# Expert layer two with standing weights, and expert weights read per tile from HBM

## The chip, the cores and the metric

The kernel runs on one core of one Trainium2 chip. The metric is the device time of one execution in microseconds, the median over runs. The core has five engines that run side by side and meet at semaphores: TensorE (PE; its weight loads are PEld), VectorE (DVE), ScalarE (ACT), GpSimd (POOL) and SyncE (SP, which here issues loads). Sixteen DMA engines move data between HBM and on-chip memory.

## The reference

The input `x` is 2 x 2048 tokens of width 128. The block is: layer norm and modulation, a gated linear recurrence along the tokens, a gated residual, a second layer norm and modulation, and a mixture of 8 experts of which each token takes its best 2:

```python
logits = silu(h @ rw1 + rb1) @ rw2 + rb2        # 128 -> 512 -> 8
k_logits, k_index = top_k(logits, 2); k_prob = softmax(k_logits)
for e in range(8):
    we = sum(where(k_index == e, k_prob, 0))
    out += we * (silu(h @ w1[e] + b1[e]) @ w2[e] + b2[e])   # 128 -> 512 -> 128
x = x + gb * out
```

Everything is float32.

## The kernel before, in words

The kernel works in 8 groups of 512 tokens for the recurrence and the router; each engine follows an order written out by hand (`PLAN`). The router gives each of the 8192 pairs of token and choice a place in `sorted_rows`, a table in HBM with a region per expert. GpSimd scatters the rows there (`dispatch`, L398 to L406); a row is the 128 values, the probability and the destination index. VectorE makes two tables from the counts: `tab_row[s]`, where tile `s` begins, and `tab_e[s]`, its expert (L716, L717). SyncE fills the end of each region with padding rows (L313 to L317). Before all this, at the start, it has read all expert weights into `w1_s` and `w2_s` (L299 to L302), behind the loads of `x`.

The expert loop then runs over `TILES` = 39 tiles of 256 rows. All engines do it with `expert_steps`: the first four steps unrolled, a hardware loop with four steps to a round, the last steps unrolled. A tile `s` passes through these hands:

- SyncE, `load` (L322): reads the table, waits until slot `u` of the ring of four (`xr`) is taken (`s_taken`), and loads the 256 rows.
- TensorE, `turn_x` (L875): two transposes into `bank[u % 2]`.
- VectorE, `prepare` (L720): copies them to `xT`, waits until the scatters of the tile that had the slot four tiles ago have landed (`s_sc[u]`, L730), copies the probabilities (`prob_t`) and destinations (`dest_t`) out of the slot, and copies layer one's weights and biases of this expert into `w1_t`.
- TensorE, `layer1` (L883): four products with the weights standing and 256 activation columns moving; in float32 each is two instructions, so 8 per tile.
- ScalarE, `hidden` (L491): four Silu activations with the bias, into `hsT`.
- TensorE, `layer2` (L893): for each half of 128 rows, four products with the activations standing and 128 columns of `w2_s` moving, and one product of three ones with `b2_s` (the bias, split into three bfloat16 parts), which adds the bias.
- VectorE, `scale_y` (L735): for each half, the result times the probability, into `yo`, with two buffers.
- GpSimd (L412 to L417): for each half, an indirect scatter into `expert_out`.

The order within a step is fixed by program order. TensorE at step `s`: `turn_x(s+1)`, `layer1(s)`, `layer2(s-1)`. VectorE at step `s`: `prepare(s+1)`, `scale_y(s-1)`. After the loop SyncE waits for all scatters, loads both choices' results, VectorE sums, gates and adds `x`, and ScalarE's queue stores.

Of the kernel before, what the change touches and what calls it, by code (L numbers as in the profile page):

```python
# [5 lines left out]
ALU = mybir.AluOpType  # L6
# [3 lines left out]
BF16 = mybir.dt.bfloat16  # L10
# [9 lines left out]
def adaln_block(nc, x, a_param, w_in, w_a, rw1, rb1, rw2, rb2, w1, b1, w2, b2, c, wmod, out):  # L20
# [22 lines left out]
    WE = HID + HC  # L43
# [8 lines left out]
    with ExitStack() as ctx:  # L52
# [18 lines left out]
        w1_s = sb("w1_s", [P, NE * WE])  # L71
        w2_s = sb("w2_s", [P, NE * HC * D])
        wmod_s = sb("wmod_s", [P, 6 * D])

        NSM = B + 1 + HC + NE * HC
# [5 lines left out]
        b1_c = smallT[:, B + 1 + HC:NSM].rearrange("p (e h) -> p e h", h=HC)  # L81
# [13 lines left out]
        ones_bf = sb("ones_bf", [P, P], BF16)  # L95
# [3 lines left out]
        b2_in = sb("b2_in", [P, NE * D // P])  # L99
        b2_r = sb("b2_r", [P, 2, NE * D // P])  # L100
        b2_p = sb("b2_p", [P, 3, NE * D // P], BF16)
        b2_s = sb("b2_s", [3, NE * D], BF16)
# [61 lines left out]
        yo = in_tx(2 * HALVES * D).rearrange("p (r n d) -> p r n d", r=2, n=HALVES)  # L164
        xT = h2T[:, :, 0:SL]
        prob_t = sb("prob_t", [P, U, HALVES, 1])
        dest_t = sb("dest_t", [P, U, HALVES, 1], I32)
        w1_t = sb("w1_t", [P, 2, WE])

# [5 lines left out]
        def sems(*names):  # L175
# [4 lines left out]
        s_small, s_wmod, s_wc, s_rw, s_w1, s_w2, s_b2in, s_b2s = sems(  # L180
            "s_small", "s_wmod", "s_wc", "s_rw", "s_w1", "s_w2", "s_b2in", "s_b2s")
# [4 lines left out]
        s_modc, s_modb, s_modok, s_softp, s_modrow, s_b2p, s_dve = sems(  # L186
            "s_modc", "s_modb", "s_modok", "s_softp", "s_modrow", "s_b2p", "s_dve")
# [12 lines left out]
        s_txp, s_xT, s_w1t, s_l1, s_hs, s_l2, s_yo, s_fin = sems(  # L200
            "s_txp", "s_xT", "s_w1t", "s_l1", "s_hs", "s_l2", "s_yo", "s_fin")
# [6 lines left out]
        xr_i = xr.bitcast(I32)  # L208
# [79 lines left out]
        def _(sp):  # L288
# [7 lines left out]
            sp.dma_start(b2_in[:, :], b2.rearrange("e (q n) -> (e q) n", q=P // NE)).then_inc(s_b2in, 16)  # L296
# [14 lines left out]

# [30 lines left out]
        def _(pool):  # L342
# [30 lines left out]
            def constants(_):  # L373
# [4 lines left out]
                p.memset(ones_h[:, :], 1.0)  # L378
                p.memset(ones_bf[:, :], 1.0).then_inc(s_const, 1)
# [32 lines left out]
            for s in range(TILES):  # L412
                for n in range(HALVES):
                    pool.wait_ge(s_yo, HALVES * s + n + 1)
                    p.indirect_dma_start(  # L415
                        expert_out[:, :], bass.IndirectOffsetOnAxis(ap=dest_t[:, s % U, n, :], axis=0),
                        yo[:, s % 2, n, :], None, bounds_check=last_row, oob_is_err=False).then_inc(s_sc[s % U], 16)  # L417
# [3 lines left out]
        def _(act):  # L421
# [3 lines left out]
            act.dma_start(small[B + 1 + HC:NSM, :], b1.rearrange("e (h p) -> (e h) p", p=P)).then_inc(s_small, 16)  # L425
# [65 lines left out]
            def hidden(s, u):  # L491
                for q in range(2):
                    act.wait_ge(s_l1, 2 * s + q + 1)
                    if q == 0 and not (static(s) and s < 2):
                        act.wait_ge(s_l2, HALVES * (s - 1))
                    for h in (2 * q, 2 * q + 1):
                        ins = nc.scalar.activation(  # L497
                            hsT[:, u % 2, h, :], bank[2 + 2 * (u % 2) + q][:, (h % 2) * SL:(h % 2 + 1) * SL],
                            ACT.Silu, bias=w1_t[:, u % 2, HID + h:HID + h + 1])
                    ins.then_inc(s_hs, 1)  # L500

            expert_steps(act, hidden, TILES)
# [8 lines left out]
        def _(dve):  # L511
# [140 lines left out]
            def late(_):  # L652
# [20 lines left out]
                dve.wait_ge(s_b2in, 16)  # L673
                link(v.tensor_copy(b2_p[:, 0, :], b2_in[:, :]))
                link(v.tensor_tensor(b2_r[:, 0, :], b2_in[:, :], b2_p[:, 0, :], ALU.subtract))
                link(v.tensor_copy(b2_p[:, 1, :], b2_r[:, 0, :]))
                link(v.tensor_tensor(b2_r[:, 1, :], b2_r[:, 0, :], b2_p[:, 1, :], ALU.subtract))
                v.tensor_copy(b2_p[:, 2, :], b2_r[:, 1, :]).then_inc(s_b2p, 1)
                v.tensor_copy(w1_s[:, :].rearrange("p (e w) -> p e w", e=NE)[:, :, HID:WE], b1_c)
# [40 lines left out]
            def prepare(s, u, e):  # L720

                dve.wait_ge(s_txp, s + 1)
                if not (static(s) and s < 2):

                    dve.wait_ge(s_l1, 2 * (s - 1))
                    dve.wait_ge(s_hs, 2 * (s - 1))
                v.tensor_copy(xT[:, u % 2, :], bank[u % 2][:, 0:SL]).then_inc(s_xT, 1)  # L727
# [3 lines left out]
                v.tensor_copy(prob_t[:, u, :, :], xr[:, u, :, D:D + 1])  # L731
                v.tensor_copy(dest_t[:, u, :, :], xr_i[:, u, :, D + 1:D + 2]).then_inc(s_taken, 1)
# [212 lines left out]
```

## Time and profile before

| | us |
|---|---|
| median of 3 runs | 374.75 (374.09 to 375.31) |
| the profiled execution | 376.18 |
| its span, first to last instruction | 374.4 |
| expert loop (first row load issued to last scatter landed) | 170.5 to 350.4 |
| TensorE busy in the span | 289.7 (77%) |
| VectorE, ScalarE, GpSimd busy | 194.9, 132.9, 175.0 |
| mean granted TensorE clock | 0.862 |

The page gives each engine's busy time, the span in 40 slices, the DMA queues, the chain that ended last and the costliest groups of instructions. The trace behind it can be asked by stretch, by line and in order of time. Times count from the span's start. Matmuls are pipelined: their durations overlap, so the distance from start to start tells what one costs in a stream, and the duration tells when its result is there. A row of the windows gives the stretch, its length, each engine's busy time with its instruction count, the granted TensorE clock as a share of 2.4 GHz, the mean share of the DMA engines, and what they moved.

### The profile page before, as it was taken

How to read it: one execution, taken by the hardware profiler on the slowest of the kernel's cores; microseconds unless marked ns; L12 is line 12 of the kernel's file. 1: busy time of each engine (PE TensorE's matmuls, PEld its weight loads, DVE VectorE, ACT ScalarE, POOL GpSimd, SP SyncE). 2: the span in 40 equal slices, each digit the busy share in tenths (PEclk: the TensorE clock that was granted, in tenths of full speed). 3: DMA queues.
4: the chain of work that ended last, by engine and by line, in shares of the span. 5: the costliest groups of instructions: out<-in, count | busy, mean ns of one | idle time of the engine just before them, and what ended most of it. 6: DMA issues, size and time to landing. Idle time of an engine off the chain costs nothing.

```text
span 374.4 us, 6145 instructions
## 1 busy us (share of the span) xinstructions
PE 289.7 (77%) x1600; PEld 224.6 (60%) x1601; DVE 194.9 (52%) x791; ACT 132.9 (36%) x267; POOL 175.0 (47%) x189
## 2 busy tenths in 40 slices
PE   0298766999999896004999999999999999999100
PEld 0244333667666475003888888888888888888000
DVE  4968799876789433501343433333334333342286
ACT  1019998533344312000433444333334433333000
POOL 1803555148878777770244444444443444444200
PEclk9999695886888868555999999999999999999655
DMA  8960000001111111253212122221211122100497
GB/s 234 326 189 15 0 2 2 0 21 39 57 44 44 43 58 50 76 146 73 55 56 65 50 62 58 70 57 55 56 43 50 51 61 65 43 29 14 108 331 234
DMA packets 41635, 28.37 MB, mean 76 GB/s; under 512 B 5464, under 2 KB 38274, under 8 KB 41617
## 3 DMA queue, kind: packets, MB, share of 16 engines
q1 hardware_dynamic: 32498, 17.56, 17.2%
q0 software_dynamic: 4544, 8.47, 7.0%
q10 hardware_dynamic: 4574, 2.13, 1.9%
q8 instruction: 7, 0.11, 0.1%
q14 instruction: 12, 0.09, 0.1%
HBM read 16.39 MB, written 12.67 MB: 78 GB/s over the span
## 4 chain that ended last, share of the span: by engine, by line
PE 54%; DVE 13%; POOL 13%; issue 7%; ACT 5%; DMA 5%; SPq 1%; POOLq 0%; DVEq 0%
PE bank L900 20%; PE bank L888 19%; POOL sorted_rows L404 11%; PE bank L836 4%; PE bank L880 4%; PE bank L902 3%; PE bank L774 2%; DMA xs<-in_L_attn_x_dram 1%; DMA av<-expert_out 1%; DVE st L524 1%; DVE hT L592 1%; POOL rs L396 1%; DVE rows L606 1%; PE bank L848 1%; DVE rows L611 1%
## 5 line engine op out<-in xcount | busy, mean ns | idle before, releaser
L415 POOL DMA_INDIRECT expert_out<-tx,dest_t x78 | 76.8, 984 | 104.8 <-DVE tx L741 98.4
L497 ACT ACTIVATE tx<-bank,w_t 128x256 f32<-128x256 f32 x156 | 64.9, 470 | 129.7 <-PE bank L888 128.9
L900 PE MATMUL bank<-w_s,tx 128*128 x624 | 86.4, 281 | 0.0
L900 PEld LDWEIGHTS bank<-w_s,tx 128*128 128x128 f32 x624 | 78.6, 191 | 4.6
L404 POOL DMA_INDIRECT sorted_rows<-rows,sloti x64 | 64.4, 1007 | 27.3 <-issue 18.2
L888 PE MATMUL bank<-h2T,w_t 128*128 128x256 f32 x312 | 75.8, 387 | 0.0
L741 DVE TENSOR_SCALAR tx<-bank,prob_t 128x128 f32<-128x128 f32 x78 | 27.3, 351 | 80.4 <-PE bank L902 80.4
L888 PEld LDWEIGHTS bank<-h2T,w_t 128*128 128x128 f32 x312 | 57.5, 194 | 6.8 <-DVE w_t L733 0.3
L836 PE MATMUL bank<-h2T,rw_s 128*128 128x512 f32 x64 | 42.8, 831 | 0.8 <-ACT h2T L470 0.8
L727 DVE COPY h2T<-bank 128x256 f32<-128x256 f32 x39 | 16.5, 424 | 46.3 <-PE bank L880 36.1
L880 PE MATMUL bank<-ident,tx 128*128 128x128 f32 x78 | 17.7, 310 | 22.0 <-DMA tx<-sorted_rows 22.0
L836 PEld LDWEIGHTS bank<-h2T,rw_s 128*128 128x128 f32 x64 | 17.1, 281 | 20.9 <-issue 20.9
L880 PEld LDWEIGHTS bank<-ident,tx 128*128 128x128 f32 x78 | 8.2, 145 | 25.2 <-issue 21.9
L371 POOL TENSOR_SCALAR qv<-qv 128x512 f32<-128x512 f32 x8 | 12.3, 1551 | 18.0 <-ACT qv L457 18.0
L733 DVE COPY w_t<-w_s 128x516 f32 x39 | 19.5, 501 | 0.0
L481 ACT ACTIVATE qv<-bank,smallT 128x512 f32<-128x512 f32 x16 | 11.0, 687 | 24.0 <-PE bank L836 24.0
L848 PEld LDWEIGHTS bank<-rw_s,av 128*128 128x128 f32 x128 | 17.6, 224 | 0.8 <-ACT av L481 0.8
L848 PE MATMUL bank<-rw_s,av 128*128 128x8 f32 x128 | 17.8, 279 | 0.3 <-ACT av L481 0.3
L902 PE MATMUL bank<-b_s,ones_bf 3*128 x78 | 17.5, 225 | 0.0
L481 ACT ACTIVATE av<-bank,smallT 128x512 f32<-128x512 f32 x16 | 10.7, 688 | 19.1 <-PE bank L836 19.1
L396 POOL TENSOR_TENSOR rs<-ve,half_neg 128x4 f32<-128x4 f32 x8 | 9.8, 1222 | 16.3 <-DVE ve L529 16.3
L524 DVE BATCH_NORM_STATS2 st<-xs 128x6 f32<-128x128 f32 x64 | 13.9, 280 | 4.9 <-DMA xs<-in_L_attn_x_dram 4.6
(157 smaller groups left out, 320.1 us busy)
## 6 DMA issues: line engine op xcount, KB each, us to landing
tx<-sorted_rows SPq DMA_DIRECT2D x39, 130.0 KB, 2.2
w_s<-in_L_ffn_w_dram SPq DMA_DIRECT2D x16, 256.0 KB, 6.0
xs<-in_L_attn_x_dram SPq DMA_DIRECT2D x8, 256.0 KB, 5.0
av<-expert_out SPq DMA_DIRECT2D x8, 256.0 KB, 4.8
qv<-expert_out SPq DMA_DIRECT2D x8, 256.0 KB, 5.3
expert_out<-tx,dest_t POOLq DMA_INDIRECT x78, 2.2
sorted_rows<-padr SPq DMA_DIRECT2D x9, 130.0 KB, 3.3
sorted_rows<-rows,sloti POOLq DMA_INDIRECT x64, 2.4
```

Of the source, the lines that this page charges most:

```text
L404: p.indirect_dma_start(sorted_rows[:, :], bass.IndirectOffsetOnAxis(ap=sloti[:, k, t:t + 1], axis=0), rows[:, t, k, :], None).then_inc(s_d ...
L415: p.indirect_dma_start(expert_out[:, :], bass.IndirectOffsetOnAxis(ap=dest_t[:, s % U, n, :], axis=0), yo[:, s % 2, n, :], None, bounds_ch ...
L481: nc.scalar.activation(hr[g % 2][:, h, :], bank[2 + h][:, :], ACT.Silu, bias=rb1_s[:, h:h + 1]).then_inc(s_hr, 1)
L497: ins = nc.scalar.activation(hsT[:, u % 2, h, :], bank[2 + 2 * (u % 2) + q][:, (h % 2) * SL:(h % 2 + 1) * SL], ACT.Silu, bias=w1_t[:, u % ...
L733: v.tensor_copy(w1_t[:, u % 2, :], w1_s[:, bass.ds(e * WE, WE)]).then_inc(s_w1t, 1)
L741: v.tensor_scalar(yo[:, u % 2, n, :], bank[6 + n][:, 0:D], prob_t[:, u, n, :], None, ALU.mult).then_inc(s_yo, 1)
L836: t.matmul(bank[2 + h][:, :], rw1_s[:, h * P:(h + 1) * P], h2T[:, g % 2, :], start=True, stop=True).then_inc(s_rl1, 1)
L848: ins = t.matmul(bank[6][:, j * NE:(j + 1) * NE], hr[g % 2][:, h, j * P:(j + 1) * P], rw2_s[:, h, :], start=(h == 0), stop=(h == HC - 1))
L880: ins = t.transpose(bank[u % 2][:, n * P:(n + 1) * P], xr[:, u, n, 0:D], ident[:, :])
L888: ins = t.matmul(bank[2 + 2 * (u % 2) + h // 2][:, (h % 2) * SL:(h % 2 + 1) * SL], w1_t[:, u % 2, h * P:(h + 1) * P], xT[:, u % 2, :], sta ...
L900: t.matmul(o, hsT[:, u % 2, h, n * P:(n + 1) * P], w2_s[:, bass.ds(e * (HC * D) + h * D, D)], start=(h == 0), stop=False)
L902: t.matmul(o, ones_bf[0:3, :], b2_s[:, bass.ds(e * D, D)], start=False, stop=True).then_inc(s_l2, 1)
```

## The change

- `w1_s` and `w2_s` are gone. `w1_t` and `w2_t` are rings of four tiles' weights. SyncE reads `tab_e[s]` into a register and loads both weights of that expert from HBM for each tile (`weights`): for the first four tiles ahead of its wait for padding and dispatch, later at the head of `load(s)`, behind a wait for layer one and layer two of tile `s-4`.
- Layer two: weights standing, 256 activation columns moving, one group of 8 instructions into `bank[6]`. The result is transposed, so ScalarE adds the bias per partition on the way out (`bias_out`, Identity, into `yT`), TensorE transposes it back in two pieces into `bank[7]` (`turn_y`), and VectorE scales both halves in one instruction.
- Orders. TensorE at step `s`: `turn_x(s+1)`, `layer1(s)`, `turn_y(s-2)`, `layer2(s-1)`. ScalarE: `bias_out(s-2)`, `hidden(s)`. VectorE: `prepare(s+1)`, `scale_y(s-2)`. One more step at the end.
- `b2` comes in with the small vectors; its split into bfloat16 parts and the products with ones are gone. `prepare` copies 5 bias columns (`bias_t`) before its wait for the transposes, and probabilities and destinations in one copy (`pd_t`). GpSimd waits once per tile.

The diff, cut to its core:

```diff
-            for e in range(NE):
-                sp.dma_start(w1_s[:, e * WE:e * WE + HID], w1[e]).then_inc(s_w1, 16)
-                sp.dma_start(w2_s[:, e * HC * D:(e + 1) * HC * D].rearrange("p (c d) -> p c d", c=HC),
-                             w2[e].rearrange("(c p) d -> p c d", p=P)).then_inc(s_w2, 16)
-
-            sp.wait_ge(s_b2p, 1)
-            for k in range(3):
-                sp.dma_start(b2_s[k:k + 1, :], b2_p[:, k, :]).then_inc(s_b2s, 16)
...
+            def weights(s, u):
+                e = sp.value_load(tab_e[0:1, bass.ds(s, 1)], min_val=0, max_val=NE - 1)
+                if not (static(s) and s < U):
+
+                    sp.wait_ge(s_l1, 2 * (s - U + 1))
+                    sp.wait_ge(s_l2, s - U + 1)
+                sp.dma_start(w1_t[:, u, :], w1[bass.ds(e, 1), :, :].rearrange("a p h -> p (a h)")).then_inc(s_wt[u], 16)
+                sp.dma_start(w2_t[:, u, :, :], w2[bass.ds(e, 1), :, :].rearrange("a (c p) d -> p (a c) d", p=P)
+                             ).then_inc(s_wt[u], 16)
+
+            for s in range(U):
+                weights(s, s)
             sp.wait_ge(s_pad, 16 * (NE + 1))
             sp.wait_ge(s_disp, 16 * TOPK * NT)
 
             def load(s, u):
+                if not (static(s) and s < U):
+                    weights(s, u)
                 r = sp.value_load(tab_row[0:1, bass.ds(s, 1)], min_val=0, max_val=NE * REG)
...
             for s in range(TILES):
+                pool.wait_ge(s_yo, s + 1)
                 for n in range(HALVES):
-                    pool.wait_ge(s_yo, HALVES * s + n + 1)
                     p.indirect_dma_start(
...
+            act.dma_start(small[NSM - NE:NSM, :], b2).then_inc(s_small, 16)
...
             def hidden(s, u):
+                act.wait_ge(s_bt, s + 1)
                 for q in range(2):
                     act.wait_ge(s_l1, 2 * s + q + 1)
                     if q == 0 and not (static(s) and s < 2):
-                        act.wait_ge(s_l2, HALVES * (s - 1))
+                        act.wait_ge(s_l2, s - 1)
...
+            def bias_out(s, u):
+                act.wait_ge(s_l2, s + 1)
+                if not (static(s) and s < 2):
+                    act.wait_ge(s_yturn, s - 1)
+                nc.scalar.activation(yT[:, u % 2, :], bank[6][:, 0:SL], ACT.Identity,
+                                     bias=bias_t[:, u, HC:HC + 1]).then_inc(s_yT_e, 1)
...
             def prepare(s, u, e):
 
-                dve.wait_ge(s_txp, s + 1)
                 if not (static(s) and s < 2):
 
                     dve.wait_ge(s_l1, 2 * (s - 1))
                     dve.wait_ge(s_hs, 2 * (s - 1))
+                if not (static(s) and s < U):
+                    dve.wait_ge(s_yT_e, s - U + 1)
+                v.tensor_copy(bias_t[:, u, :], bias_s[:, bass.ds(e, 1), :].rearrange("p a h -> p (a h)")).then_inc(s_bt, 1)
+                dve.wait_ge(s_txp, s + 1)
                 v.tensor_copy(xT[:, u % 2, :], bank[u % 2][:, 0:SL]).then_inc(s_xT, 1)
                 if not (static(s) and s < U):
 
                     dve.wait_ge(s_sc[u], 16 * HALVES * (rounds(s, u) - 1))
-                v.tensor_copy(prob_t[:, u, :, :], xr[:, u, :, D:D + 1])
-                v.tensor_copy(dest_t[:, u, :, :], xr_i[:, u, :, D + 1:D + 2]).then_inc(s_taken, 1)
-                v.tensor_copy(w1_t[:, u % 2, :], w1_s[:, bass.ds(e * WE, WE)]).then_inc(s_w1t, 1)
+                v.tensor_copy(pd_t[:, u, :, :], xr[:, u, :, D:ROW]).then_inc(s_taken, 1)
 
             def scale_y(s, u):
-                for n in range(HALVES):
-                    dve.wait_ge(s_l2, HALVES * s + n + 1)
-                    if n == 0 and not (static(s) and s < 2):
...
+                dve.wait_ge(s_yturn, s + 1)
+                if not (static(s) and s < 2):
+
+                    dve.wait_ge(s_sc[(u - 2) % U], 16 * HALVES * rounds(s - 2, (u - 2) % U))
+                v.tensor_tensor(yo[:, u % 2, :, :], bank[7][:, 0:SL].rearrange("p (n d) -> p n d", n=HALVES),
+                                pd_t[:, u, :, 0:1].to_broadcast([P, HALVES, D]), ALU.mult).then_inc(s_yo, 1)
...
             def step(s, u):
                 if not static(s) or s + 1 < TILES:
                     prepare(s + 1, (u + 1) % U, expert_of(s + 1))
-                if not static(s) or s >= 1:
-                    scale_y(s - 1, (u - 1) % U)
-
-            dve.wait_ge(s_w1, 16 * NE)
+                if not static(s) or s >= 2:
+                    scale_y(s - 2, (u - 2) % U)
+
...
-            def layer2(s, u, e):
+            def layer2(s, u):
                 pe.wait_ge(s_hs, 2 * (s + 1))
+                if not (static(s) and s < 1):
+                    pe.wait_ge(s_yT_e, s)
+                for h in range(HC):
+                    ins = t.matmul(bank[6][:, 0:SL], w2_t[:, u, h, :], hsT[:, u % 2, h, :],
+                                   start=(h == 0), stop=(h == HC - 1))
+                ins.then_inc(s_l2, 1)
+
+            def turn_y(s, u):
+                pe.wait_ge(s_yT_e, s + 1)
+                if not (static(s) and s < 1):
+                    pe.wait_ge(s_yo, s)
                 for n in range(HALVES):
...
+                    ins = t.transpose(bank[7][:, n * P:(n + 1) * P], yT[:, u % 2, n * P:(n + 1) * P], ident[:, :])
+                ins.then_inc(s_yturn, 1)
```

## Rows read from the trace of the kernel before

**Rows 1.** Windows: length, busy PE, PEld, DVE, ACT, POOL, granted clock, DMA, GB/s.

```profile
100.00:150.00 50.00, 43.86 (x237) 31.12 (x236) 30.31 (x170) 15.02 (x28) 39.37 (x39) 0.81 0.15 49
180.00:260.00 80.00, 80.00 (x513) 69.50 (x512) 30.75 (x109) 30.87 (x76) 35.38 (x36) 1.00 0.21 59
```

**Rows 2.** Timeline of TensorE, one tile: start us, us, engine, line, what.

```profile
252.94 0.44 PE L880 MATMUL bank<-ident,tx 128*128 128x128 f32 x2
253.21 1.89 PE L888 MATMUL bank<-h2T,w_t 128*128 128x256 f32 x8
254.94 1.05 PE L900 MATMUL bank<-w_s,tx 128*128 x8
...
257.33 0.44 PE L880 MATMUL bank<-ident,tx 128*128 128x128 f32 x2
```

**Rows 3.** Groups of instructions: busy us, mean ns, idle before, releaser.

```profile
L497 ACT ACTIVATE tx<-bank,w_t 128x256 f32<-128x256 f32 x156 | 64.9, 470 | 129.7 <-PE bank L888 128.9
L727 DVE COPY h2T<-bank 128x256 f32<-128x256 f32 x39 | 16.5, 424 | 46.3 <-PE bank L880 36.1
L733 DVE COPY w_t<-w_s 128x516 f32 x39 | 19.5, 501 | 0.0
```

**Rows 4.** Timeline of VectorE: the small copies of one tile.

```profile
193.06 0.17 DVE L731 COPY prob_t<-tx 128x2 f32<-128x2 f32 x1
193.13 0.16 DVE L732 COPY dest_t<-tx 128x2 int32<-128x2 int32 x1
```

**Rows 5.** Chain that ended last, around the last scatters; then L415's landing times.

```profile
343.82 0.36 DVE tx L741
...
344.45 0.98 POOL expert_out L415
...
345.73 0.98 POOL expert_out L415
...
348.31 2.12 DMA expert_out<-tx,dest_t
...
DMA to landing us min/median/max: 2.1/2.2/3.1
```

**Rows 6.** Windows, as rows 1, while the initial loads of expert weights run.

```profile
10.00:20.00 10.00, 3.58 (x14) 3.19 (x15) 9.10 (x53) 0.41 (x2) 7.35 (x18) 1.00 1.10 329
```

**Rows 7.** The loop's start: timeline and chain; then lines L300, L301 (ns min/median/max).

```profile
164.34 1.53 SPq L309 DMA_DIRECT2D sorted_rows<-padr  x2
...
169.81 0.27 SPq L323
...
170.53 0.41 SPq L327
...
171.55 0.04 SPq L327
...
171.70 2.22 DMA tx<-sorted_rows
...
182.97 1.89 PE L888 MATMUL bank<-h2T,w_t 128*128 128x256 f32 x8
...
L300 SPq DMA_DIRECT2D w_s<-in_L_ffn_w_dram x8: 505/739/1203, 9.2 to 18.2; - x8
...
L301 SPq DMA_DIRECT2D w_s<-in_L_ffn_w_dram x8: 434/435/901, 9.7 to 19.4; - x8
```

**Rows 8.** Timeline of ScalarE in the router: the table load, then a copy.

```profile
64.09 1.28 ACT L481 ACT_TABLE_LOAD   x1
...
67.72 0.58 ACT L470 COPY h2T<-bank 128x512 f32<-128x512 f32 x1
```

**Rows 9.** Timeline of VectorE in the first 31 us; then the chain there.

```profile
13.43 0.29 DVE L548 COPY smallT<-bank 128x39 f32<-128x39 f32 x1
...
29.62 0.17 DVE L674 CAST b_p<-b_in 128x8 bf16<-128x8 f32 x1
...
30.80 0.70 ACT av L455
```

More of the change, by code:

```diff
@@ L199, in adaln_block @@
         s_xr = sems(*(f"s_xr{i}" for i in range(U)))
-        s_txp, s_xT, s_w1t, s_l1, s_hs, s_l2, s_yo, s_fin = sems(
-            "s_txp", "s_xT", "s_w1t", "s_l1", "s_hs", "s_l2", "s_yo", "s_fin")
+        s_wt = sems(*(f"s_wt{i}" for i in range(U)))
+        s_txp, s_xT, s_bt, s_l1, s_hs, s_l2, s_yT_e, s_yturn, s_yo, s_fin = sems(
+            "s_txp", "s_xT", "s_bt", "s_l1", "s_hs", "s_l2", "s_yT_e", "s_yturn", "s_yo", "s_fin")
         s_taken, s_out = sems("s_taken", "s_out")
@@ L498, in hidden, with step @@
                             hsT[:, u % 2, h, :], bank[2 + 2 * (u % 2) + q][:, (h % 2) * SL:(h % 2 + 1) * SL],
-                            ACT.Silu, bias=w1_t[:, u % 2, HID + h:HID + h + 1])
+                            ACT.Silu, bias=bias_t[:, u, h:h + 1])
                     ins.then_inc(s_hs, 1)
-            expert_steps(act, hidden, TILES)
+            def bias_out(s, u):
[4 more added lines that the diff above has]
+                                     bias=bias_t[:, u, HC:HC + 1]).then_inc(s_yT_e, 1)
+            def step(s, u):
+                if not static(s) or s >= 2:
+                    bias_out(s - 2, (u - 2) % U)
+                if not static(s) or s < TILES:
+                    hidden(s, u)
+            expert_steps(act, step, TILES + 2)
             for g in range(NG):
@@ L749, in step @@
                     prepare(s + 1, (u + 1) % U, expert_of(s + 1))
-                if not static(s) or s >= 1:
-                    scale_y(s - 1, (u - 1) % U)
-            dve.wait_ge(s_w1, 16 * NE)
+                if not static(s) or s >= 2:
+                    scale_y(s - 2, (u - 2) % U)
             dve.wait_ge(s_tab, 1)
             prepare(0, 0, expert_of(0))
-            expert_steps(dve, step, TILES + 1)
+            expert_steps(dve, step, TILES + 2)
             for g in range(NG):
@@ L883, in layer1 @@
             def layer1(s, u):
-                pe.wait_ge(s_w1t, s + 1)
+                pe.wait_ge(s_wt[u], 32 * rounds(s, u))
+                pe.wait_ge(s_xT, s + 1)
                 for h in range(HC):
@@ L888, in layer1 @@
                     ins = t.matmul(bank[2 + 2 * (u % 2) + h // 2][:, (h % 2) * SL:(h % 2 + 1) * SL],
-                                   w1_t[:, u % 2, h * P:(h + 1) * P], xT[:, u % 2, :], start=True, stop=True)
+                                   w1_t[:, u, h * P:(h + 1) * P], xT[:, u % 2, :], start=True, stop=True)
                     if h % 2:
                         ins.then_inc(s_l1, 1)
-            def layer2(s, u, e):
+            def layer2(s, u):
                 pe.wait_ge(s_hs, 2 * (s + 1))
-                for n in range(HALVES):
-                    if not (static(s) and s < 1):
-                        pe.wait_ge(s_yo, HALVES * (s - 1) + n + 1)
-                    o = bank[6 + n][:, 0:D]
-                    for h in range(HC):
-                        t.matmul(o, hsT[:, u % 2, h, n * P:(n + 1) * P], w2_s[:, bass.ds(e * (HC * D) + h * D, D)],
-                                 start=(h == 0), stop=False)
-                    t.matmul(o, ones_bf[0:3, :], b2_s[:, bass.ds(e * D, D)], start=False, stop=True).then_inc(s_l2, 1)
-            def expert_of(s):
-                return pe.value_load(tab_e[0:1, bass.ds(s, 1)], min_val=0, max_val=NE - 1)
+                if not (static(s) and s < 1):
[8 more added lines that the diff above has]
+                    pe.wait_ge(s_yo, s)
+                for n in range(HALVES):
+                    ins = t.transpose(bank[7][:, n * P:(n + 1) * P], yT[:, u % 2, n * P:(n + 1) * P], ident[:, :])
+                ins.then_inc(s_yturn, 1)
             turn_x(0, 0)
@@ L913, in step @@
                     layer1(s, u)
-                if not static(s) or s >= 1:
-                    layer2(s - 1, (u - 1) % U, expert_of(s - 1))
-            expert_steps(pe, step, TILES + 1)
+                if not static(s) or s >= 2:
+                    turn_y(s - 2, (u - 2) % U)
+                if not static(s) or 1 <= s <= TILES:
+                    layer2(s - 1, (u - 1) % U)
+            expert_steps(pe, step, TILES + 2)
 _INS = ['L0_attn_x', 'L0_attn_a_param', 'L0_attn_w_in', 'L0_attn_w_a', 'L0_ffn_rw1', 'L0_ffn_rb1', 'L0_ffn_rw2',
```

55 lines of the change are left out of this document (19 added, 36 removed).

## Prediction

> **What bounds the kernel now.** I read the table by windows first, for the stage that the change touches. From 180 to 260 us, in the expert loop, TensorE is busy for the whole stretch at a granted clock of 1.00, that is 2.4 GHz, and no other engine passes half [rows 1]. Then TensorE's instructions in order of time: one tile is two transposes (0.27 us from start to start), layer one (1.73) and layer two with its bias products (2.39), 4.39 us in all, and the next tile's transposes start at once [rows 2]. The loop is 39 such tiles, so TensorE's own work is the bound. In the groups of instructions the partners have room: ScalarE 4 x 0.47 = 1.9 us per tile, GpSimd 2 x 1.29 = 2.6 us (from scatter to scatter; 0.98 busy) [rows 3, 5]. The chain that ended last leaves TensorE at the last layer two and goes over VectorE, GpSimd's scatters and their landing [rows 5].
>
> **TensorE's part.** The change takes away 16 weight loads with 128 moving columns and two bias products, 2.39 us, and puts in 8 with 256 columns. That is the shape of layer one, so 1.73 us. It adds two transposes, 0.27. A tile falls to 0.27 + 1.73 + 0.27 + 1.73 = 4.00 us, 0.39 less [rows 2]. If nothing else bound, 37 steps would give back 14 us. What matters is which loops between the engines now close in less than 4.0 us.
>
> **ScalarE** gets one more activation of 256 columns, 5 x 0.47 = 2.35 us per tile, under 4.0: hidden. The bias add of tile s-2 starts when its layer two ends and is done 0.5 us later, while TensorE transposes and does layer one for 2.0 us. **VectorE** loses the 516-column weight copy (0.50 mean) and one small copy, gets a tiny bias copy, and its two scalings of 128 columns (0.36 each) become one of 256, for which I take 0.42 from the 256-column copy out of PSUM [rows 3, 5]. Its work falls; its order is the trouble.
>
> **The scatter loop (the new bound).** At step s VectorE does `prepare(s+1)` and then a scaling. `prepare(s+1)` waits in its middle until the scatters of tile s-3, which read the same slot of the ring of four, have landed. Before, that step scaled tile s-1, so tile s-3 had been scaled two steps earlier and the loop had two periods to close. Now the step scales tile s-2, because layer two's result goes through ScalarE and a transpose first. So tile s-3 was scaled in the step just before, and everything must close in one period: scaling ends, GpSimd starts the first scatter (0.27 to 0.28), the second 1.29 later, it lands 2.2 later, VectorE wakes (0.04), the copy of probabilities starts and the scaling 0.10 after it (the small copies start 0.07 apart), the scaling 0.42 [rows 4, 5]. Sum 0.28 + 1.29 + 2.2 + 0.04 + 0.10 + 0.42 = 4.33 us. This is above 4.00 and just under 4.39. What queues behind VectorE's wait is the scaling of tile s-2; TensorE waits for it before its next transpose back, and the next layer two stands behind that.
>
> To it comes what the new traffic does to the landing. A tile now reads 512 KB of weights beside 130 KB of rows and 128 KB of scatter. The initial loads ran at 329 GB/s with every DMA engine full [rows 6], so the weights alone take 1.6 us of all engines per tile, where the loop now has a share of about 0.2 [rows 1]. The landing has 2.1, 2.2 and 3.1 us as least, median and most [rows 5]. No row shows a scatter beside such a load; the bounds are 0 (it falls into the gaps) and +0.9 (the longest). I take +0.15, nearer to the lower end, since the engines stay idle for over a third of a period. The period is then 4.48 us; each 0.1 us of it is 3.5 us of time.
>
> **The SyncE loop (close behind).** `load(s)` now issues two weight loads before the rows, and they wait for layer two of tile s-4, the last thing in TensorE's step s-3. The rows are wanted at the start of step s-1, one step later. After TensorE's last start: the product finishes 0.16 later (1.89 against 1.73), wake 0.04, address work and first load 0.15 + 0.51, second 0.19 + 0.43, then from the table read to the row load 0.72 plus some 0.2 around it, landing 2.2 [rows 2, 7]. That is 4.5 us. A late load holds every second step: period (4.5 + 4.0 + 0.1)/2 = 4.30 us, under 4.48, hidden by the scatter loop. It would decide from a landing 0.4 us longer.
>
> **Start.** After the padding stores SyncE was idle from 165.87 to about 169.7, waiting for the dispatch scatters. Now it issues four pairs of weight loads there, each 0.72 (table read to first load) + 0.69 + 0.48 = 1.89 us, 7.6 in all. The first row load moves from 170.53 to 165.91 + 7.57 + 0.06 + 0.72 = 174.26: +3.7 us, of which nothing is hidden, as TensorE sits and waits for exactly this load [rows 7]. The first layer two gives back 0.66, so layer one of the third tile starts 3.0 us later than its 182.97 [rows 7].
>
> **End.** The pipeline is one stage deeper. In the scatter loop tile 35's scaling is the last one that waits for a slot. It ends 182.97 + 3.0 + 2.63 + 35T, where 2.63 is layer one, two transposes with their tail (0.44), a wake and the scaling (1.73 + 0.44 + 0.04 + 0.42). From there GpSimd's scatters bound, eight of them (tiles 35 to 38) 1.29 apart: 0.28 + 7 x 1.29 + 2.12 = 11.4 us until the last lands. The same path by TensorE (two layers two, two bias adds, two transposes) takes 10.0, so it hides. Before, the last landed at 350.43 [rows 5].
>
> **Sum.** 182.97 + 3.0 + 2.63 + 11.4 + 35T - 350.43 = 35T - 150.4. At 4.48 us it is +6.4. The load of x, the first stage, the router and the last stage stay. The 4.2 MB of early weight loads vanish, but they stood behind all loads of x; six small VectorE operations of 0.17, started 0.2 apart, vanish near 30 us, some 1.1 us, while the chain there runs over ScalarE [rows 9]. I put both at zero; if the cover is gone they are worth -1. The third change there, one more load on ScalarE's queue of 0.3 to 0.5 us, is covered by VectorE, which picks up its result only after six groups of statistics, at 13.43 [rows 9]. The profiled execution took 376.18 us (span 374.4), 1.4 above the median of 374.75, so it gives 382.6 and the median 381.15.
>
> **Two rules beside rows.** Scatters land in 2.2 us at a DMA share of 0.2 [rows 1, 5]. The Trainium skill, DMA: Bandwidth & Descriptors (Latency and other measured facts), has an HBM latency of 0.2 us on average and 2 us at high load, most of a transfer's fixed cost. By it alone the estimate of the landing goes up to some 4 us; no row here has the loop at high load. ScalarE ran copies after Silu activations with no table load but the first Silu's (1.28 us) [rows 8], but no row has Identity there. The Trainium skill, ScalarE: Activation LUTs (Table sets), says that cheap functions, identity among them, are in every set, so no reload; it prices a switch at 2.66 us, by which two a tile would be an estimate of 5.3.
>
> **Rivals.**
> - Traffic stretches the landing: to the 3.1 of the longest row. T = 4.33 + 0.9 = 5.23, +33, 408 us. For it: weights treble the bytes. Against: the engines would be some 55 to 60% busy. Chance 0.04.
> - The SyncE loop binds, with a landing 0.5 longer behind its own weights: T = 4.55, +9, 384. Against: at 1.6 us the weights should have left before the rows are issued. Chance 0.12.
> - Identity is not in Silu's table: 2.35 + 2 x 1.28 = 4.92 us on ScalarE, +22, 397. Chance 0.03.
> - The clock: now full through the loop because TensorE never stops. From 100 to 150 us TensorE was busy 88% and the mean clock was 0.81 [rows 1]. TensorE would be 90% busy. With the same mean, 38% of the time would go at 1.2 GHz with 8.0 us a tile, T = 5.4, +38, 413. Against: the pauses are about 0.5 us each, and that other stretch is of much thinner products. Chance 0.05.
> - Faster: the scatter loop closes at its floor. With the shortest landing of 2.1 the loop is 4.23 us and the SyncE loop about 4.2: 35 x 4.23 - 150.4 = -2.3, 372.4. It decides below T = 4.27. For it: 1.6 us of loads leave long gaps. Chance 0.12.
> - Faster still: TensorE alone binds at 4.0, which needs a landing of 1.8 that no row has: -10, 364. Chance 0.03.
>
> **Numbers.** The forecast, T from 4.35 to 4.65, has 0.52, and a narrow strip from 4.26 to 4.35 has 0.09. Faster by over 0.3% (1.1 us, about what a measurement can tell) 0.15; within it 0.10, the strip and the forecast's lower edge (a T of 4.33 is +1.1); slower 0.75, the rest of the forecast and the four slow rivals. The range goes from 374.5 (T = 4.29, to leave out the faster cases) to 391 (T = 4.76, past the SyncE loop).
>
> **What would show it.** Right: TensorE's tile at 4.0 us of work and the rest idle before transposes back or before layer two, VectorE's probability copy released by scatter landings, GpSimd's next scatter 4.4 to 4.6 us after its last, first transposes near 176.5. Wrong: the idle time before transposes of x (SyncE), periods of 4.0, scatters landing past 2.8, table loads in ScalarE's loop, or a granted clock under 1.

## The result and the profile after

The changed kernel takes 386.25 us (median of 10 runs, 384.06 to 388.54) where the kernel before took 375.03 (10 runs, 372.82 to 376.54): ratio 1.0305, 95% interval 1.0267 to 1.0343. It is 11.2 us slower. The forecast was 6.4 us slower, so direction and new bound were right and the size was 4.8 us short. The profiled execution took 387.78 us (span 386.0), against 376.18 (span 374.4) before.

First the page of the changed kernel: the chain by line, then four groups (count, busy us, mean ns, idle time before and its releaser).

```profile
DMA 28%; DVE 16%; POOL 16%; PE 14%; issue 11%; SPq 7%; ACT 5%; POOLq 0%; DVEq 0%
...
L413 POOL DMA_INDIRECT expert_out<-tx,pd_t x78 | 76.7, 983 | 118.5 <-DVE tx L749 105.7
...
L742 DVE COPY pd_t<-tx 128x4 f32<-128x4 f32 x39 | 6.6, 169 | 99.6 <-DMA expert_out<-tx,pd_t 99.6
L885 PE MATMUL bank<-ident,tx 128*128 128x128 f32 x78 | 16.7, 300 | 43.1 <-DMA tx<-sorted_rows 42.9
...
L506 ACT ACTIVATE yT<-bank,bias_t 128x256 f32<-128x256 f32 x39 | 18.5, 473 | 46.2 <-PE bank L904 46.2
```

The chain has its largest share, 28%, in DMA. VectorE's copy of probabilities (L742) waited 99.6 us for landings of scatters: the new bound, in the place that the forecast named. But TensorE also waited 42.9 us for row loads (L885), which the forecast had as hidden. The windows of the expert loop say the same; [rows 1] have the same view of before, with TensorE always busy and a DMA share of 0.21.

```profile
220.00:320.00 100.00, 91.69 (x449) 74.18 (x448) 23.37 (x89) 48.47 (x114) 43.98 (x46) 1.00 0.61 172
```

The clock is full, the DMA share is 0.61 and the core moves 172 GB/s. One tile in order of time (start, duration, engine, line; in brackets the idle time before it and its releaser):

```profile
253.79 0.44 PE L885 MATMUL bank<-ident,tx 128*128 128x128 f32 x2
253.94 0.35 SPq L310 DMA_DIRECT2D w_t<-in_L_ffn_w_dram  x1
254.07 1.91 PE L894 MATMUL bank<-h2T,w_t 128*128 128x256 f32 x8
254.11 0.17 DVE L742 COPY pd_t<-tx 128x4 f32<-128x4 f32 x1 [2.33 <-DMA expert_out<-tx,pd_t]
254.38 0.42 DVE L749 TENSOR_TENSOR tx<-bank,pd_t 128x256 f32<-128x256 f32 x1
...
255.08 0.98 POOL L413 DMA_INDIRECT expert_out<-tx,pd_t  x1 [2.27 <-DVE tx L749]
...
255.61 0.38 SPq L326 DMA_DIRECT2D tx<-sorted_rows  x1
255.81 0.38 PE L913 MATMUL bank<-ident,yT 128*128 128x128 f32 x2
256.03 1.89 PE L904 MATMUL bank<-tx,w_t 128*128 128x256 f32 x8
256.36 0.98 POOL L413 DMA_INDIRECT expert_out<-tx,pd_t  x1 [0.30 <-issue]
...
258.39 0.44 PE L885 MATMUL bank<-ident,tx 128*128 128x128 f32 x2 [0.47 <-DMA tx<-sorted_rows]
...
258.67 0.17 DVE L742 COPY pd_t<-tx 128x4 f32<-128x4 f32 x1 [2.72 <-DMA expert_out<-tx,pd_t]
```

Both loops can be followed here. VectorE's copy at 254.11 releases the scaling, that the scatters at 255.08 and 256.36; the second lands 2.27 later and the next copy starts at 258.67. And the row load issued at 255.61, 1.67 us behind the first weight load, lands just as TensorE starts its next transposes at 258.39. The two loops close within 0.3 us of each other.

Where the 11.6 us between the two spans lie, cut at the same events:

| stretch | before | after | forecast |
|---|---|---|---|
| span's start to tables ready | 155.5 | 152.5 | 155.5 |
| to the first scatter | 26.7 | 33.4 | 33.4 |
| tile 0's first scatter to tile 35's | 153.7 | 164.0 | 156.8 |
| of it, the first four periods | 17.6 | 24.0 | 17.9 |
| to the last scatter's issue | 12.5 | 9.0 | 9.0 |
| to the end | 26.1 | 27.2 | 26.1 |

The start of the loop and its drain came out as worked out. The loop is 7.2 us over the forecast: 6.0 in its first four periods, 1.2 in the other 31 (4.52 each against 4.48). No gain can be read from the first row: the nine kernels of the experiments, with nearly the same code there, have their tables at 152.8 to 155.8 us (one trace each), and there is one trace of the kernel before. The 1 us of the last row lies inside their spread too (25.8 to 27.2). So the total is nearer to the forecast (4.8 us short) than the loop is (7.2 short), because these parts happen to go the other way.

### The profile page after: what moved, and what is told of

The parts are those of the page before. It is cut to its first block, busy times and chain, and to the rows that moved or that the text cites. A ratio compares the mean times of both kernels' runs of the same rounds, so it can differ in the third digit from the quotient of the medians.

```text
span 386.0 us, 5592 instructions
## 1 busy us (share of the span) xinstructions
PE 276.1 (72%) x1288; PEld 205.7 (53%) x1288; DVE 169.8 (44%) x709; ACT 151.6 (39%) x306; POOL 176.4 (46%) x188
## 3 DMA queue, kind: packets, MB, share of 16 engines
q10 hardware_dynamic: 4590, 2.14, 1.9%
## 4 chain that ended last, share of the span: by engine, by line
DMA 28%; DVE 16%; POOL 16%; PE 14%; issue 11%; SPq 7%; ACT 5%; POOLq 0%; DVEq 0%
DMA expert_out<-tx,pd_t 24%; POOL expert_out L413 10%; PE bank L843 6%; POOL sorted_rows L402 5%; DVE tx L749 4%; SPq L335 3%; PE bank L855 3%; PE bank L894 2%; DMA qv<-expert_out 2%; DVE st L537 1%; PE bank L781 1%; DMA xs<-in_L_attn_x_dram 1%; SPq L302 1%; DVE hT L605 1%; DMA tx<-sorted_rows 1%
## 5 line engine op out<-in xcount | busy, mean ns | idle before, releaser
L413 POOL DMA_INDIRECT expert_out<-tx,pd_t x78 | 76.7, 983 | 118.5 <-DVE tx L749 105.7
L497 ACT ACTIVATE tx<-bank,bias_t 128x256 f32<-128x256 f32 x156 | 65.2, 470 | 79.5 <-PE bank L894 78.8
L894 PE MATMUL bank<-h2T,w_t 128*128 128x256 f32 x312 | 77.3, 392 | 0.2 <-DVE h2T L738 0.2
L904 PE MATMUL bank<-tx,w_t 128*128 128x256 f32 x312 | 74.4, 381 | 0.0
L904 PEld LDWEIGHTS bank<-tx,w_t 128*128 128x128 f32 x312 | 56.9, 192 | 6.2
L742 DVE COPY pd_t<-tx 128x4 f32<-128x4 f32 x39 | 6.6, 169 | 99.6 <-DMA expert_out<-tx,pd_t 99.6
L885 PE MATMUL bank<-ident,tx 128*128 128x128 f32 x78 | 16.7, 300 | 43.1 <-DMA tx<-sorted_rows 42.9
L885 PEld LDWEIGHTS bank<-ident,tx 128*128 128x128 f32 x78 | 8.9, 145 | 55.1 <-DMA tx<-sorted_rows 27.7
L506 ACT ACTIVATE yT<-bank,bias_t 128x256 f32<-128x256 f32 x39 | 18.5, 473 | 46.2 <-PE bank L904 46.2
L736 DVE COPY bias_t<-bias_s 128x5 f32 x39 | 7.3, 187 | 30.3 <-PE bank L894 21.8
L370 POOL TENSOR_SCALAR qv<-qv 128x512 f32<-128x512 f32 x8 | 14.0, 1761 | 13.4 <-ACT qv L456 13.4
L749 DVE TENSOR_TENSOR tx<-bank,pd_t 128x256 f32<-128x256 f32 x39 | 16.5, 424 | 7.8 <-PE bank L913 4.5
L855 PEld LDWEIGHTS bank<-rw_s,av 128*128 128x128 f32 x128 | 17.6, 225 | 0.8 <-ACT av L480 0.8
```

What stands on the lines that cost most here:

```text
L413: p.indirect_dma_start(expert_out[:, :], bass.IndirectOffsetOnAxis(ap=pd_i[:, s % U, n, 1:2], axis=0), yo[:, s % 2, n, :], None, bounds_ch ...
L497: ins = nc.scalar.activation(hsT[:, u % 2, h, :], bank[2 + 2 * (u % 2) + q][:, (h % 2) * SL:(h % 2 + 1) * SL], ACT.Silu, bias=bias_t[:, u, ...
L506: nc.scalar.activation(yT[:, u % 2, :], bank[6][:, 0:SL], ACT.Identity, bias=bias_t[:, u, HC:HC + 1]).then_inc(s_yT_e, 1)
L749: v.tensor_tensor(yo[:, u % 2, :, :], bank[7][:, 0:SL].rearrange("p (n d) -> p n d", n=HALVES), pd_t[:, u, :, 0:1].to_broadcast([P, HALVES ...
L855: ins = t.matmul(bank[6][:, j * NE:(j + 1) * NE], hr[g % 2][:, h, j * P:(j + 1) * P], rw2_s[:, h, :], start=(h == 0), stop=(h == HC - 1))
L885: ins = t.transpose(bank[u % 2][:, n * P:(n + 1) * P], xr[:, u, n, 0:D], ident[:, :])
```

## The experiments

All are compared with the kernel before on the same chip, whose medians in the three groups of runs were 375.55, 373.88 and 374.17 (375.03 beside the changed kernel). The changed kernel and the first kernel with resident weights have ten runs, the others four; period and landings are read from one trace each. "Period" is the mean distance between the first scatters of tiles 4 and 32; "landing", further down, is the mean of each tile's second scatter over the same tiles.

| kernel | median us | ratio (95%) | period | its first four periods |
|---|---|---|---|---|
| changed kernel | 386.25 | 1.0305 (1.0267 to 1.0343) | 4.526 | 5.99 |
| copy behind the scaling | 385.60 | 1.0269 (1.0194 to 1.0345) | 4.523 | 4.53 |
| rows first | 381.51 | 1.0212 (1.0128 to 1.0297) | 4.386 | 4.88 |
| both | 362.70 | 0.9683 (0.9618 to 0.9748) | 3.895 | 3.89 |
| a quarter of the weight bytes | 381.89 | 1.0165 (1.0085 to 1.0245) | 4.382 | 4.83 |
| resident weights, new layer two | 375.27 | 1.0027 (1.0001 to 1.0054) | 4.437 | 4.89 |
| the same, copy behind the scaling | 356.97 | 0.9561 (0.9514 to 0.9608) | 3.895 | 3.89 |
| old layer two, weights from HBM | 389.10 | 1.0436 (1.0381 to 1.0490) | 4.656 | 4.81 |
| both, two early pairs | 359.47 | 0.9613 (0.9589 to 0.9638) | 3.895 | 3.89 |
| weights at the scaling | 404.52 | 1.0833 (1.0753 to 1.0913) | 5.137 | 5.47 |

**The copy behind the scaling.** It takes VectorE's wait for tile `s-3`'s scatters from in front of the scaling of tile `s-2`, which gives the scatter loop two periods.

```diff
                 v.tensor_copy(xT[:, u % 2, :], bank[u % 2][:, 0:SL]).then_inc(s_xT, 1)
+            def take(s, u):
                 if not (static(s) and s < U):
                     dve.wait_ge(s_sc[u], 16 * HALVES * (rounds(s, u) - 1))
...
                     scale_y(s - 2, (u - 2) % U)
+                if not static(s) or s + 1 < TILES:
+                    take(s + 1, (u + 1) % U)
```

> Changed kernel, with VectorE's copy of probabilities (the one that waits for scatter landings) moved behind the scaling of the same step. My theory, two loops: the scatter loop then has two periods to close and drops out, the SyncE loop (weight loads ahead of the rows, issued only after layer two of tile s-4) stays and holds the period at 4.35 to 4.45 us where the changed kernel's steady stretch had 4.52; the row loads stay the releaser of TensorE's transposes. Time 379 to 384 us (the changed kernel 386.25). Rival one, the scatter loop is the only bound: period 4.0 to 4.1, 365 to 370 us. Rival two, neither loop but the DMA traffic as such: no change, 386.

Measured 385.60 us: no gain, a miss. The waits of 200 to 340 us (total us, times, longest), in this kernel:

```profile
DVE tx L751 <- PE bank L918: 46.9, 31, 1.7
DVE pd_t L744 <- DMA expert_out<-tx,pd_t: 25.0, 28, 2.2
PEld bank L890 <- DMA tx<-sorted_rows: 24.0, 24, 1.7
```

VectorE's scaling now waits for TensorE's transposes, and its wait for the landings fell from 83.5 us (below) to 25.0. TensorE still waits for rows, and the periods alternate between some 5.0 and 4.0 us: a late row load holds every second step, as the forecast described that loop. It closes in 4.52, over the 4.35 to 4.45 expected; the forecast's 4.30 for this loop had the row loads land in 2.2 us, and here they take 2.9. The long first four periods are gone (4.53 against 5.99). Of the two profiled spans (385.6 and 386.0) this kernel's is 5.0 us shorter from tile 0's first scatter to tile 35's, 1.4 longer from there to the last, and its tables are 3.3 late by chance. The medians differ by 0.65 us; why they do not show more of the start's gain is left open, and the interval of its ratio (its lower end is 382.8 us) leaves room for some of it.

**Rows first.** SyncE issues the row load ahead of that step's weight loads.

```diff
             def load(s, u):
-                if not (static(s) and s < U):
-                    weights(s, u)
                 r = sp.value_load(tab_row[0:1, bass.ds(s, 1)], min_val=0, max_val=NE * REG)
...
                              .rearrange("(n p) r -> p n r", p=P)).then_inc(s_xr[u], 16)
+                if not (static(s) and s < U):
+                    weights(s, u)
```

> Changed kernel, with each row load issued ahead of that step's two weight loads instead of behind them. Two loops: TensorE no longer waits for rows, the scatter loop (2.1 us of fixed steps and a landing of 2.3 to 2.5) stays and holds the period at 4.4 to 4.6; TensorE now waits at the transpose back or ScalarE's bias add instead. Time 380 to 386 us. Rival, the SyncE loop is the only bound in fact and the scatter loop merely in step with it: period 4.0 to 4.1, 365 to 370 us. DMA traffic as such: no change, 386.

Measured 381.51 us. The waits of the same stretch, first the changed kernel's, then this one's:

```profile
DVE pd_t L742 <- DMA expert_out<-tx,pd_t: 83.5, 30, 4.2
...
PEld bank L885 <- DMA tx<-sorted_rows: 22.2, 25, 1.7
PE bank L885 <- DMA tx<-sorted_rows: 12.3, 19, 1.3
```

```profile
DVE pd_t L742 <- DMA expert_out<-tx,pd_t: 83.6, 32, 2.8
...
PE bank L913 <- DVE tx L749: 7.6, 29, 0.5
```

No row load is waited for any more, the scatter loop alone is left, and TensorE waits for the scaling ahead of its transposes back (L913). So each of the two loops alone holds the kernel at about 4.4 to 4.5 us, and taking one away shows little. (The 4.7 us between the medians is just outside what these runs leave open: the intervals of the two ratios overlap between 1.0267 and 1.0297.)

**Both edits together.**

> Both edits together, same instructions and the same bytes as the changed kernel. Two loops: TensorE's own 4.0 us per tile becomes the bound, the scatters may land late without harm, 362 to 369 us, so under the kernel before (375). DMA traffic as the bound: it stays over 380, with loads of rows or weights landing after 4 us and more.

Measured 362.70 us, 3.2% faster than before. The windows of this kernel:

```profile
220.00:320.00 100.00, 100.00 (x515) 86.84 (x514) 29.30 (x103) 55.42 (x129) 50.13 (x52) 1.00 0.74 199
```

TensorE is busy for the whole stretch at full clock, at a DMA share of 0.74: the period of 3.895 us is its own work. The 4.526 of the changed kernel was therefore waits in two loops, and not a lack of DMA bandwidth.

**A quarter of the weight bytes** keeps every issue and wait and shrinks the transfers from the fifth tile on.

```diff
-                sp.dma_start(w1_t[:, u, :], w1[bass.ds(e, 1), :, :].rearrange("a p h -> p (a h)")).then_inc(s_wt[u], 16)
+                n1, n2 = (HID, HC) if static(s) and s < U else (D, 1)
+                sp.dma_start(w1_t[:, u, 0:n1], w1[bass.ds(e, 1), :, 0:n1].rearrange("a p h -> p (a h)")).then_inc(s_wt[u], 16)
...
```

> Changed kernel, from the fifth tile on each weight load brings only a quarter of the bytes (128 of 512 columns of layer one, one of four blocks of layer two), so later tiles compute with old weights; instructions, waits and order are the same. Two loops: landings of scatters fall to 2.2 and the slow first tiles (24 us for the first four periods) go to 4.35 each, the period stays 4.33 to 4.4 since the fixed steps of the scatter loop remain: 374 to 378 us. DMA traffic as the bound: period 4.0 to 4.1, 362 to 367 us. Traffic without any part: 386.

It leaves out three quarters of each later tile's weights, so what it computes is not the block and only its time is of use. Measured 381.89 us: the period of 4.382 and the landing of 2.24 are what was expected, the total is 4 to 8 us over it, a miss. One of the first four periods still took 6.2 us, behind a landing of 3.94, and the start costs its full price, since the first four pairs are whole.

**Resident weights with the new layer two.** The weights are read once at the start as before, and VectorE copies a tile's 512 columns of `w1` and 512 of `w2` out of them; no weight is read from HBM in the loop.

```diff
+                v.tensor_copy(w1_t[:, u, :], w1_s[:, bass.ds(e * HID, HID)])
+                v.tensor_copy(w2_t[:, u, :, :].rearrange("p h d -> p (h d)"),
+                              w2_s[:, bass.ds(e * HC * D, HC * D)]).then_inc(s_bt, 1)
```

> The new layer two alone: all expert weights are read once at the start, as in the kernel before, and VectorE copies each tile's w1 and w2 into the ring of four (two 512-column copies of about 0.45 us, ahead of its wait); pipeline and scatter wait are those of the changed kernel. Theory, two loops: no SyncE loop and no late start; the scatter loop stays with its 2.13 us of fixed steps and an undisturbed landing of 2.2 to 2.3, so period 4.35 to 4.4 and 371 to 376 us, as the kernel before. Rival, all of the loss is the reading from HBM: period 4.0, 360 to 363.

Measured 375.27 us, ratio 1.0027: standing weights alone gain nothing, though they take 0.5 us of work per tile from TensorE, since the order on VectorE holds the period at 4.437. The same kernel with the copy behind the scaling:

> As e5_resident (weights read once, new layer two, 375.3 us), with VectorE's copy of probabilities moved behind the scaling, so that the scatter loop has two periods. If that loop alone held e5_resident at a period of 4.35, TensorE's own 3.9 us per tile becomes the bound and the time is 357 to 360 us, near e9_both_start, whose weights come from HBM. If VectorE's weight copies or something else held it, it stays over 370.

Measured 356.97 us, the fastest of all. That one edit is worth 18.3 us by the medians (17 by the ratios, since the two kernels ran on different chips) where no row load stands behind weights, and nothing in the changed kernel, where rows do.

**Old layer two, weights from HBM.** The kernel before with the reading per tile in place of the reading at the start; VectorE then copies only the biases.

> The reading from HBM alone: the kernel before with its own layer two (4.39 us of TensorE per tile) and its scatter wait of two periods, but weights read per tile into a ring of four behind layer two of tile s-4, ahead of the rows. Two loops: the SyncE loop holds the period at (4.95 + 4.45)/2 = 4.7 us, the start costs 4.6 us more, 388 to 392 us. Rival, the loss belongs to the new layer two: period 4.39, only the start, 379 to 380.

Measured 389.10 us, 1.0436. Its period is 4.656 against 4.39 before: TensorE's work of 4.39 per tile waits for row loads that stand behind the weights. Reading from HBM in this order is worse than no change, whatever layer two does.

**Both, with two early pairs.** Only the weights of tiles 0 and 1 are loaded ahead of the wait for dispatch; those of 2 and 3 follow the first row loads.

```diff
-            for s in range(U):
+            for s in range(2):
                 weights(s, s)
```

> As e3_both (rows ahead of weights, late copy), but only two of the first four pairs of weight loads are issued ahead of the wait for dispatch; the others follow their rows. If the late start is SyncE's issue of four pairs, the first row load goes out some 3 us earlier after the tables are ready and lands in 2.2 to 2.6 us instead of about 3.5: 358 to 360 us (e3_both 362.7). If it is the dispatch scatters that set the start, no change, 362 to 363.

Measured 359.47 us. The first rows and transposes of this kernel (starts 170.12 and 172.47; the tables were ready at 153.77):

```profile
170.12 2.66 SPq L324 DMA_DIRECT2D tx<-sorted_rows  x3
...
172.47 0.66 PE L890 MATMUL bank<-ident,tx 128*128 128x128 f32 x2 [22.93 <-DMA tx<-sorted_rows]
```

The transposes start 18.7 us behind the tables, against 22.0 in the changed kernel and 17.4 before. The other 1.3 us are no longer SyncE's issues: it has issued the second pair by 167.61 and then waits for the last dispatch scatter, which takes longer to land beside the two pairs than in the kernel before (the chains of both, this kernel first):

```profile
165.00 4.29 DMA sorted_rows<-rows,sloti
```

```profile
166.74 2.99 DMA sorted_rows<-rows,sloti
```

The first row load goes out 0.8 us behind that landing in both. In the changed kernel the same scatter took 5.35 us and landed 1.3 us ahead of the row load, where 0.8 us would do, so by these numbers SyncE's issues alone held up only the last 0.5 us. No run has fewer issues with the same early traffic.

**Weights at the scaling.** Rows first, and the weight loads also wait for the scaling of tile `s-4`, which puts them next to the scatters.

```diff
                     sp.wait_ge(s_l2, s - U + 1)
+                    sp.wait_ge(s_yo, s - U + 1)
```

> As e2_rows_first (381.5 us, scatter loop alone, period 4.39), with one wait more on SyncE: the weight loads of tile s also wait for the scaling of tile s-4, so they go out with its scatters instead of 1.0 us after the second. Bytes, instructions and TensorE's work are the same. If a scatter that starts within half a microsecond to a microsecond of a weight load lands in 3.7 to 5 us, the loop goes to 5.5 to 6.5 us a tile: 415 to 455 us. If only the mean traffic matters, landings stay at 2.3 and the time at 381 to 383.

Measured 404.52 us: in the direction expected, but under the range of 415 to 455. The second scatter, for which the loop waits, starts 1.3 us behind the pair and lands in 3.00 us; it is the first that starts within 0.1 us of it, and lands in 3.7. The landings of all scatters (least, median, most), first in this kernel, then in the changed one, then with rows first:

```profile
DMA to landing us min/median/max: 2.1/3.2/4.3
```

```profile
DMA to landing us min/median/max: 2.1/2.6/5.1
```

```profile
DMA to landing us min/median/max: 2.1/2.3/4.0
```

The same bytes, moved in time, change the landing and with it the period. The next section takes that up.

## Why the prediction was right, and where it was short

**The scatter loop: right, and its fixed part to 0.01 us.** The forecast summed 2.13 us of fixed steps and a landing. The periods and landings of tiles 4 to 32:

| kernel | landing | period | difference |
|---|---|---|---|
| changed kernel | 2.39 | 4.526 | 2.14 |
| rows first | 2.25 | 4.386 | 2.14 |
| a quarter of the bytes | 2.24 | 4.382 | 2.14 |
| resident weights | 2.27 | 4.437 | 2.16 |
| weights at the scaling | 3.00 | 5.137 | 2.14 |

A landing that goes from 2.24 to 3.00 carries the period with it, one for one. In the changed kernel the landing averages 2.39 us where 2.35 was forecast, so the +0.15 for traffic in steady state was about right, though not for the reason given: with rows first, the same traffic costs hardly anything (2.25).

**What fell short: one landing for the whole loop.** The forecast charged 35 equal periods. The chain of the changed kernel at the loop's start (start, duration, what):

```profile
185.85 0.99 POOL expert_out L413
...
187.15 3.64 DMA expert_out<-tx,pd_t
...
192.88 5.07 DMA expert_out<-tx,pd_t
...
200.22 2.26 DMA expert_out<-tx,pd_t
...
204.57 4.43 DMA expert_out<-tx,pd_t
```

SyncE's first weight loads of later tiles are beside them (its queue, same stretch):

```profile
187.06 0.35 SPq L310 DMA_DIRECT2D w_t<-in_L_ffn_w_dram  x1
...
192.08 0.35 SPq L310 DMA_DIRECT2D w_t<-in_L_ffn_w_dram  x1
...
195.99 0.35 SPq L310 DMA_DIRECT2D w_t<-in_L_ffn_w_dram  x1
...
204.40 0.35 SPq L310 DMA_DIRECT2D w_t<-in_L_ffn_w_dram  x1
```

The scatters at 187.15, 192.88 and 204.57 start within 0.8 us of a 512 KB pair and take 3.64 to 5.07 us; that at 200.22 has none within 4 us and takes 2.26. Four periods came to 24.0 us instead of 17.9: 6.0 of the 7.2 us that the loop is over the forecast. In each such period the one-period loop passes the whole delay on: the four landings are 6.0 us over four times 2.35. Not all of it is due to weights: the kernel with resident weights also had one landing of 4.03 us, for tile 0, and a first period of 6.1, whose cause no run shows. With the copy behind the scaling no first period is jammed, in four kernels of four (3.9 to 4.5 on average), whatever the landings are.

**The SyncE loop: closer than forecast, and it shares the bound.** Two of its terms were wrong, in opposite directions. The address work and the issues are shorter: 1.67 us from the first weight load to the row load, against 2.0 by the terms given. The landing is longer, 2.8 median for row loads in the changed kernel, against 2.2. In the tile shown: 0.38 until the last product is there, 0.23 to the first weight issue, 1.67, and 2.78 until TensorE starts, 5.06; from the end of TensorE's stream, as the forecast counted, 4.84. (The forecast's own terms add up to 4.60; its 4.5 was too low by an error of addition.) Its formula then gives (4.84 + 3.9 + 0.1)/2 = 4.42, and 4.52 was measured where this loop is alone. The tile shown is a short one: over tiles 8 to 33 of the kernel with the copy behind the scaling, TensorE starts 3.02 us (median) behind the row load's issue, which makes the loop 5.08 and the period 4.54. With the old layer two its own terms give (4.91 + 4.39 + 0.1)/2 = 4.70, and 4.656 was measured. The longer landing does not come from the place behind the weights: with rows first it is 2.8 as well, and 2.2 with a quarter of the weight bytes. The rival "SyncE loop binds" had the right mechanism: its landing is 0.6 over the 2.2, past the 0.4 from which the forecast had it decide, but the scatter loop is just as long. "At 1.6 us the weights should have left before the rows are issued" was the argument against it, and it fell: the rows are issued 1.67 us after the first weight load and 1.2 after the second, and a weight load takes 3.0 to land.

**The start: right in sum, with two terms that cancel.** The four early pairs went out 1.6 us apart (2.1 between the first two), not 1.89 (issues of 0.35 and 0.38 against 0.51 and 0.43), so the first row load went out 2.9 us later behind the tables than before, not 3.7. But it landed after 3.96 us behind 2 MB of weights, where 2.2 had been taken. From tables to first scatter 33.4 us were forecast and measured; that the two errors cancel is luck. The forecast also left out what the early pairs do to the dispatch scatters, the last of which landed in 5.35 us against 2.99; here that stayed hidden behind SyncE's issues.

**TensorE, ScalarE, clock, end: right.** All three kernels with TensorE as the bound run at 3.895 us per tile, against 4.00 (two transposes cost 0.22, not 0.27). Once the loop was filled (from 185 us), the granted clock was 1.00 and fell only in the long first periods: 0.72 from 200 to 205 us, after TensorE had been busy for 2.40 of the 5 us before. The drain took the forecast 9.0 us. So three rivals (Identity, the clock, TensorE alone) did not come about, nor did the loop at its floor; "traffic stretches the landing" came true for three of the first four tiles, at more than its price, and not for the loop. ScalarE ran Silu and Identity in turn at 0.47 us each with no table load in the loop; by this, the trace agrees with the Trainium skill, ScalarE: Activation LUTs (Table sets), that identity is in every set. The Trainium skill, DMA: Bandwidth & Descriptors (Latency and other measured facts), has 2 us of HBM latency at high load instead of 0.2; here, at a share of 0.61, the median landing of all scatters rose from 2.2 to 2.6 us and the longest from 3.1 to 5.1 [rows 5], and with the weights at the scaling the share is 0.53 and the loop's landing 3.00, with rows first 0.64 and 2.25. So here the moment decides more than the mean share does.

**What the two halves of the change are worth.** The new layer two gains nothing by itself (375.27) and 17 us with the copy moved (356.97). The reading from HBM costs 11 us more in the order written (386.25 against 375.27), and some 2 us with rows first, the copy moved and two early pairs (359.47 against 356.97, on two chips; the intervals of their ratios overlap). So most of its price is paid where a loop has no slack, and little of it is bandwidth as such. The best version with reading per tile is 3.9% faster than the kernel before (0.9613, 0.9589 to 0.9638), the best of all 4.4% (0.9561, 0.9514 to 0.9608).

## What to carry to other kernels

When an added stage makes a pipeline one step deeper, write down for every ring which wait stands in front of which work and how many periods its loop now has; a wait that used to have two periods and now has one is worth more than the work saved, and moving one small copy behind the next instruction can give it back. Where two loops are nearly as long, take both away before judging either: one edit gave 0.6 us, the other 4.7, the two together 23.5. Issue small loads that are waited for ahead of large ones that are not, and price a landing in a one-period loop by its mean with the long cases in it (2.39 in steady state and 3.85 over the first four tiles here), not by its median (2.29).

## What the runs showed of the hardware

How long an indirect scatter of 128 rows takes to land depends on when it starts beside a 512 KB pair of weight loads from HBM. Over eight kernels, the second scatter of a tile, by the time since the pair's first issue:

| start of the scatter | landing, mean us |
|---|---|
| no load near, or the pair issued some 1 us after it | 2.1 to 2.25 |
| 2.5 to 3 us after the issue (changed kernel, 13) | 2.29 |
| 2 to 2.5 us after (changed kernel, 11) | 2.50 |
| 1 to 1.5 us after (weights at the scaling, 35) | 3.0 |
| 0.5 to 1 us after (old layer two, 8) | 3.4, once 5.07 in the changed kernel |
| within 0.5 us of it (copy behind the scaling, 25; both edits, 26) | 3.7, 3.8 |

The second scatter of a tile often stands behind a first one that is itself late, so the first ones are the cleaner check. They say the same: 3.7 us where they start within 0.1 us behind the pair (weights at the scaling, 35), 3.05 at 1 to 1.5 us (changed kernel, 14), 2.6 at 2 to 2.5 us (rows first, 28) and 2.4 at 2.5 to 3 us (both edits, 26). The rows are means with exceptions: with resident weights, and no weight load in the loop at all, single scatters still took 3.1 to 4.0 us, and one with the copy behind the scaling took 4.2 us, 3.5 us behind a pair. In the kernels that read from HBM with the copy moved, ten of the 39 second landings are not in the trace, and 19 with the old layer two.

In the two fastest kernels that read from HBM these landings are 3.6 to 3.8 us on average and cost nothing, since the loop has two periods. Why the scatter is late is not shown: both use the same 16 DMA engines and the same memory, and no run tells the two apart. Nor is it shown why the second scatter of tile 0 took 4.0 us with resident weights, and why execution times of nearly the same code ahead of the loop differ by 3 us.
